# Decoder with experts: the order of the last expert unit, a fourth buffer for its products, and the final normalization shared by two engines

## What was changed

- In the last unit both input rounds come ahead of the output round of unit 14; the two output rounds come last.
- The products between of the last input round (`v == 31`) go to a fourth buffer, `mid_last`, which lies in the input tile of the first pair of batches (`xc[:, 0]`). All other rounds use `v % 3` as before.
- `mv` and `rstd` of the final normalization have their own tiles, one part for each pair. VectorE also computes the bias -mean/std (`fnb`); ScalarE scales the eight rows of the first pair and rows 0 to 2 of the second with it, VectorE rows 3 to 7 of the second.
- The square root of the first pair moves from the output round of unit 14 to that of unit 15; its Newton step (`final_scale(0)`) stands behind the first bank that VectorE weighs in that round.
- The stores follow the new order of rows: two of one batch each, then four of 1, 2, 3 and 2 row tiles.

```diff
@@ -215,10 +215,13 @@
 
     yield "in", 0, 0
     yield "in", 0, 1
-    for n in range(1, UNITS):
+    for n in range(1, UNITS - 1):
         yield "in", n, 0
         yield "out", n - 1, None
         yield "in", n, 1
+    yield "in", UNITS - 1, 0
+    yield "in", UNITS - 1, 1
+    yield "out", UNITS - 2, None
     yield "out", UNITS - 1, None
 
 
@@ -395,6 +398,10 @@
         s5 = [xc[:, 0, n, 2].rearrange("p k n -> p (k n)").bitcast(F32) for n in range(2)]
         s2_own = sb(ctx, "s2", [P, 2, 512])
         s2 = [s2_own[:, n] for n in range(2)]
+        fmv = sb(ctx, "fmv", [P, PAIRS, 2 * TT, 2])
+        frs = sb(ctx, "frs", [P, PAIRS, 2 * TT])
+        fnb = sb(ctx, "fnb", [P, PAIRS, 2 * TT])
+        mid_last = xc[:, 0].rearrange("p h b k n -> p h (b k n)")[:, :, 3 * 1024:3 * 1024 + 7 * 512].rearrange("p h (m n) -> p h m n", m=7)
 
         w_fold = nc.dram_tensor("w_fold", (2, 3, D, F), F32, kind="Internal").ap()
 
@@ -487,7 +494,9 @@
         f_step = sem("f_step")
         f_var = sem("f_var")
         f_rstd = sem("f_rstd")
+        f_bias = sem("f_bias")
         y_ready = sem("y_ready")
+        y_act = sem("y_act")
         y_stored = sem("y_stored")
 
 
@@ -580,6 +589,10 @@
         def wait_mid(eng, n, name):
 
             eng.wait_ge(mid_lo, 7 * (2 * n + 1) + MID_ORDER.index(name) + 1)
+
+        def mid_buffer(v):
+
+            return mid_last if v == 2 * UNITS - 1 else mid16[:, v % 3]
 
         def mid_value(name):
             if name in ("m11", "m21"):
@@ -718,13 +731,14 @@
                     wait_slice(sp, q - 2)
                 load_slice(q)
             y = a["y"].rearrange("(c t p) d -> c p t d", p=P, t=TT)
-            for c in range(B - 1):
-                sp.wait_ge(y_ready, c * TT + TT)
+            for c in range(2):
+                sp.wait_ge(y_act, c * TT + TT)
                 sp.dma_start(y[c], resid[:, c * TT:(c + 1) * TT, :]).then_inc(y_stored, 16)
-            for t in range(TT):
-                sp.wait_ge(y_ready, (B - 1) * TT + (t + 1))
-                sp.dma_start(y[B - 1, :, t], resid[:, (B - 1) * TT + t, :]).then_inc(y_stored, 16)
-            sp.wait_ge(y_stored, 16 * (B - 1 + TT))
+            rows_of = a["y"].rearrange("(g p) d -> p g d", p=P)
+            for t0, t1, done, count_ in ((3, 4, y_ready, 1), (4, 6, y_ready, 3), (0, 3, y_act, 2 * TT + 3), (6, 8, y_ready, 5)):
+                sp.wait_ge(done, count_)
+                sp.dma_start(rows_of[:, 2 * TT + t0:2 * TT + t1], resid[:, 2 * TT + t0:2 * TT + t1, :]).then_inc(y_stored, 16)
+            sp.wait_ge(y_stored, 16 * (2 + 4))
 
 
         @block.gpsimd
@@ -887,7 +901,7 @@
                     i = v * 7 + MID_ORDER.index(name)
                     blk = MID_BLK[name]
                     pool.wait_ge(mid_hi, i + 1)
-                    nc.gpsimd.tensor_tensor(mid16[:, v % 3, 1, blk], mid_value(name), mid16[:, v % 3, 0, blk], ALU.subtract)\
+                    nc.gpsimd.tensor_tensor(mid_buffer(v)[:, 1, blk], mid_value(name), mid_buffer(v)[:, 0, blk], ALU.subtract)\
                         .then_inc(mid_lo, 1)
 
             late = None
@@ -1200,7 +1214,7 @@
                             wait_mid(pe, n, [name for name in MID_ORDER if MID_BLK[name] == M_BLK[m]][0])
                         for t in range(2):
                             ts = slice((2 * x + t) * P, (2 * x + t + 1) * P)
-                            mm = product(banks[:, bank, t * 256:(t + 1) * 256], lambda h, i: mid16[:, (2 * n + i) % 3, h, M_BLK[m], ts],
+                            mm = product(banks[:, bank, t * 256:(t + 1) * 256], lambda h, i: mid_buffer(2 * n + i)[:, h, M_BLK[m], ts],
                                          lambda h, i: wd16[:, h, D_BLK[m], i], 2, first and t == 0, t == 1)
                     mm.then_inc(c_mm, 1)
 
@@ -1412,9 +1426,15 @@
             nc.scalar.activation(rt[:, 5], rt[:, 4], ACT.Exp, scale=-1.0 / 0.1).then_inc(r_act, 1)
             nc.scalar.activation(rt[:, 6], rt[:, 4], ACT.Exp, scale=-1.0 / 0.3).then_inc(r_act, 1)
 
-            def final_norm(p):
+            def final_root(p):
                 act.wait_ge(f_var, (p + 1) * 2 * TT)
-                nc.scalar.activation(rstd[:, :], mv[:, :, 1], ACT.Sqrt, bias=eps[:, 0:1]).then_inc(f_rstd, 1)
+                nc.scalar.activation(frs[:, p], fmv[:, p, :, 1], ACT.Sqrt, bias=eps[:, 0:1]).then_inc(f_rstd, 1)
+
+            def final_rows(p, tiles):
+                act.wait_ge(f_bias, p + 1)
+                for t in tiles:
+                    row = resid[:, p * 2 * TT + t, :]
+                    nc.scalar.activation(row, row, ACT.Identity, bias=fnb[:, p, t:t + 1], scale=frs[:, p, t:t + 1]).then_inc(y_act, 1)
 
             def copy(r, name, x):
 
@@ -1433,7 +1453,7 @@
 
             def mid_high(v, name):
                 act.wait_ge(mid_step, 8 * v + {"m11": 1, "m22": 2, "S3": 4, "S1": 5, "S2": 6, "m21": 7, "S4": 8}[name])
-                scaled(mid16[:, v % 3, 0, MID_BLK[name]], mid_value(name), 1.0).then_inc(mid_hi, 1)
+                scaled(mid_buffer(v)[:, 0, MID_BLK[name]], mid_value(name), 1.0).then_inc(mid_hi, 1)
 
             late = None
             for r, (kind, n, f) in enumerate(C_ROUNDS):
@@ -1449,12 +1469,14 @@
                 if EARLY <= r + 3 < len(SLICES):
                     slice_high(r + 3)
                 if kind == "out":
+                    if n == UNITS - 1:
+                        final_root(0)
                     for x in range(2):
                         copy(r, "C", x)
-                    if n == UNITS - 2:
-                        final_norm(0)
                     if n == UNITS - 1:
-                        final_norm(1)
+                        final_rows(0, range(2 * TT))
+                        final_root(1)
+                        final_rows(1, LAST_ACT)
                     continue
                 v = 2 * n + f
                 act.wait_ge(c_mm, after(r, 2, 0))
@@ -1789,14 +1811,19 @@
                     at = c % 2 * TT + t
                     dve.wait_ge(out_step, 16 * (UNITS - 2 + c // 2 + 1))
                     final.link(nc.vector.bn_stats(stats[:, at, :], resid[:, c * TT + t, :]))
-                    nc.vector.bn_aggr(mv[:, at, :], stats[:, at, :]).then_inc(f_var, 1)
-
-            def final_norm(p):
+                    nc.vector.bn_aggr(fmv[:, c // 2, at, :], stats[:, at, :]).then_inc(f_var, 1)
+
+            def final_scale(p):
+
+                y, t, v = frs[:, p], nwt[:, :], fmv[:, p, :, 1]
                 dve.wait_ge(f_rstd, p + 1)
-                refine(final, 0, 2 * TT)
-                for t in range(2 * TT):
-                    row = resid[:, p * 2 * TT + t, :]
-                    ts_(row, row, mv[:, t, 0:1], rstd[:, t:t + 1], ALU.subtract, ALU.mult).then_inc(y_ready, 1)
+                final.link(nc.vector.reciprocal(y, y))
+                final.link(tt_(t, y, y, ALU.mult))
+                final.link(stt(out=t, in0=v, scalar=EPS, in1=t, op0=ALU.add, op1=ALU.mult))
+                final.link(ts_(t, t, -0.5, 1.5, ALU.mult, ALU.add))
+                final.link(tt_(y, y, t, ALU.mult))
+                final.link(stt(out=fnb[:, p], in0=fmv[:, p, :, 0], scalar=-1.0, in1=y, op0=ALU.mult, op1=ALU.mult))
+                dve.sem_inc(f_bias, 1)
 
             dve.wait_ge(ranks, E)
             weigh()
@@ -1884,6 +1911,8 @@
                         weighed(i, j, x, saved[x])
 
                 weighed_bank(0, 0, 2, "D")
+                if n == UNITS - 1:
+                    final_scale(0)
                 weighed_saved(1, 1, s5, "A", 1)
                 weighed_saved(0, 1, s2, "E", 3)
                 weighed_bank(1, 0, 4, "C")
@@ -1898,8 +1927,6 @@
                         weigh_first()
                     if r == 1:
                         weigh_second()
-                    if r == len(C_ROUNDS) - 2:
-                        final_norm(0)
                 else:
                     add(r, n)
                     if n == UNITS - 2:
@@ -1907,9 +1934,14 @@
                         moments(1)
             moments(2)
             moments(3)
-            final_norm(1)
-
-
+            final_scale(1)
+            for t in LAST_DVE:
+                row = resid[:, 2 * TT + t, :]
+                ts_(row, row, fmv[:, 1, t, 0:1], frs[:, 1, t:t + 1], ALU.subtract, ALU.mult).then_inc(y_ready, 1)
+
+
+LAST_ACT = (0, 1, 2)
+LAST_DVE = (3, 4, 5, 6, 7)
 FREE = 16
 A_NORM = TT + 5
 TOP_STEPS = 1 + 2 * ((TOPK - 1) // 8)
```

## What the kernel has to compute

```python
def _layernorm(x, axis=-1, eps=1e-05):
    m = jnp.mean(x, axis=axis, keepdims=True)
    v = jnp.var(x, axis=axis, keepdims=True)
    return (x - m) / jnp.sqrt(v + eps)

    weights = _router_weights(x, Wr, temperature)
    gate = jnp.einsum('btd,edf->ebtf', x, Wg)
    up = jnp.einsum('btd,edf->ebtf', x, Wu)
    ...
    mid = jax.nn.silu(gate) * up
    out = jnp.einsum('ebtf,efd->ebtd', mid, Wd)
    ...
    return jnp.einsum('bte,ebtd->btd', weights, out)

x = _layernorm(x + _L0_attn_ref(x, ...), axis=-1)
x = _layernorm(x + _L0_xattn_ref(x, ...), axis=-1)
x = _layernorm(x + _L0_ffn_ref(x, ...), axis=-1)
```

## The kernel as it stood

| what | value |
|---|---|
| time, median of 3 runs | 1641.51 us (1632.34 to 1644.31) |
| span of the profiled execution | 1639.8 us |
| TensorE (PE) busy | 1465.8 us, 89% |
| VectorE (DVE) busy | 1194.8 us, 73% |
| ScalarE (ACT) busy | 900.5 us, 55% |
| GpSimd (POOL) busy | 778.2 us, 47% |
| the chain that ended last | PE 67%, DVE 14%, issue 9%, POOL 5%, ACT 4% |
| PE at L1168 (all expert products) in that chain | 48% |
| ACT copies of a 128x512 bank, mean of one | 578 ns |
| PE busy, 1560 to 1580 / 1580 to 1600 / 1600 to 1610 / 1610 to 1620 us | 20.00 / 15.77 / 8.05 / 10.00 us |
| granted TensorE clock in the same stretches | 1.00 / 0.91 / 1.00 / 1.00 |
| DVE busy, 1610 to 1620 / 1620 to 1630 / 1630 to 1640 us | 8.56 / 9.25 / 4.21 us |

### One profiled run, no edit

How to read it: one execution, slowest core, us unless ns; L and a number is a source line. 1 busy time by engine, 2 the same in 40 slices (tenths; PEclk the granted TensorE clock), 3 DMA queues, 4 the chain that set the end, 5 groups by cost and what they waited for, 6 DMA issues and landing times.

```text
span 1639.8 us, 27856 instructions
## 1 busy us (share of the span) xinstructions
PE 1465.8 (89%) x10404; PEld 898.9 (55%) x10404; DVE 1194.8 (73%) x2027; ACT 900.5 (55%) x1448; POOL 778.2 (47%) x693
## 2 busy tenths in 40 slices
PE   6699888897688889587999999999999999999984
PEld 2357666575544444243655665566556665666554
DVE  3777796978359999967776667666766676667657
ACT  3357676765544544554465556555655565556542
POOL 3745261821313314778464456445644564456422
PEclk9899898988589999878999999999999999999997
DMA  9500010003010210120001000100010001000002
GB/s 297 200 27 2 28 53 29 27 28 104 27 52 27 77 52 1 58 72 13 26 27 39 27 27 27 39 27 26 27 39 27 26 27 39 27 27 27 13 1 103
DMA packets 68148, 74.68 MB, mean 46 GB/s; under 512 B 9008, under 2 KB 46512, under 8 KB 66992
## 3 DMA queue, kind: packets, MB, share of 16 engines
q1 hardware_dynamic: 67440, 68.68, 12.9%
q10 hardware_dynamic: 576, 4.19, 0.7%
HBM read 49.66 MB, written 10.49 MB: 37 GB/s over the span
## 4 chain that ended last, share of the span: by engine, by line
PE 67%; DVE 14%; issue 9%; POOL 5%; ACT 4%; SPq 1%; DMA 0%; DVEq 0%; ACTq 0%; POOLq 0%
PE banks L1168 48%; PE banks L913 7%; PE banks L1006 2%; PE banks L1022 2%; PE banks L967 2%; PE banks L984 2%; DVE nmf L1547 2%; ACT pf L1260 1%; DVE wk L1667 1%; DVE top L1671 1%; PE banks L1008 1%; DVE cat L1529 1%; DVE attf L1678 1%; POOL mid L890 1%; POOL xsum L817 1%
## 5 line engine op out<-in xcount | busy, mean ns | idle before, releaser
L1168 PE MATMUL banks<-xc,w 128*128 128x512 f16 x2688 | 588.9, 381 | 15.6 <-ACT banks L1211 15.6
L1168 PEld LDWEIGHTS banks<-xc,w 128*128 128x128 f16 x2688 | 263.8, 98 | 335.3 <-ACT banks L1211 21.3
L1168 PE MATMUL banks<-wd,mid 128*128 128x256 f16 x2688 | 296.5, 273 | 4.7 <-ACT banks L1211 2.8
L1168 PEld LDWEIGHTS banks<-wd,mid 128*128 128x128 f16 x2688 | 262.8, 98 | 39.3 <-ACT banks L1211 3.1
L890 POOL TENSOR_TENSOR mid<-m,mid 128x512 f16<-128x512 f32 x64 | 74.6, 1165 | 315.5 <-ACT mid L1211 315.4
L1211 ACT ACTIVATE banks<-banks 128x512 f32<-128x512 f32 x192 | 108.3, 578 | 186.6 <-PE banks L1168 186.6
L890 POOL TENSOR_TENSOR mid<-msum,mid 128x512 f16<-128x512 f32 x128 | 186.1, 1472 | 0.0
L1492 DVE SCALAR_TENSOR_TENSOR w<-stage,w 128x512 f16<-128x512 f32 (+1 forms) x56 | 62.9, 1163 | 103.7 <-ACT w L1211 103.7
L1211 ACT ACTIVATE mid<-msum 128x512 f16<-128x512 f32 x128 | 81.1, 634 | 86.2 <-DVE msum L1854 30.1
L782 POOL TENSOR_TENSOR plo<-pf,phi 128x1280 f16<-128x1280 f32 x24 | 63.6, 2654 | 118.5 <-ACT phi L1211 118.4
L1547 DVE TENSOR_REDUCE nmf<-banks 128x1 f32<-128x512 f32 (+3 forms) x256 | 107.1, 480 | 10.2 <-PE banks L986 9.7
(11 more groups left out here) (252 smaller groups left out, 2975.0 us busy)
## 6 DMA issues: line engine op xcount, KB each, us to landing
stage<-w_fold SPq DMA_DIRECT2D x24, 256.0 KB, 3.0
stage<-in_Wg SPq DMA_DIRECT2D x24, 256.0 KB, 3.2
stage<-in_Wu SPq DMA_DIRECT2D x24, 256.0 KB, 3.1
stage<-in_Wd SPq DMA_DIRECT2D x24, 256.0 KB, 2.8
vcat<-vnext SPq DMA_DIRECT2D x8, 528.0 KB, 3.5
x_in<-in_x SPq DMA_DIRECT2D x4, 1024.0 KB, 6.4
x_res<-in_x SPq DMA_DIRECT2D x4, 1024.0 KB, 6.3
c_raw<-in_ctx SPq DMA_DIRECT2D x4, 1024.0 KB, 5.5
```

Of the source, the lines that this page charges most:

```text
L1168: mm = nc.tensor.matmul(out, l(x, i), r(y, i), start=start and i == 0 and j == 0, stop=stop and i == k - 1 and j == 2, skip_group_check=True)
```

## Expected

TensorE was taken as the limit until about 1620 us, apart from holes around the last unit, then VectorE's chain of waits. Savings of 4.2 + 1.6 + 1.9 = 7.8 us plus 1.1 us made 8.9 us: 1632.6 us, range 1626 to 1639.

## Timing with the edit

The edit hardly moved the run time (-0.48%).

| | before | changed kernel |
|---|---|---|
| median | 1638.94 us (1632.29 to 1647.47, 20 runs) | 1633.11 us (1620.97 to 1638.51, 20 runs) |
| ratio | 1 | 0.9952, 95% interval 0.9936 to 0.9968 |
| span of the profiled execution | 1639.8 us | 1622.7 us |
| first expert product starts at | 719.89 us | 711.82 us |
| first expert product to the end of the span | 919.9 us | 910.9 us |

The change is worth about 0.5%, 7.9 us by the ratio (1638.94 x 0.0048). The two profiled spans differ by 17.1 us, but 8.1 us of that lie ahead of the first expert product, where both kernels have the same work. The yardstick for all that follows is therefore the time from the first expert product to the end of the span: 919.9 and 910.9 us, 9.0 us apart.

The account below looks back on a forecast made before the run.

Parts of the forecast that it names:

- The hole of 4.23 us: Before the last input half, TensorE idles 4.23 us behind ScalarE's square root; with both input halves first, 4.2 us goes.
- The lower clock behind the hole, 1.6 us: Behind the hole, 60 products take 14.72 us against 12.90 us for 59 undisturbed; about 1.6 us goes.
- The waits for low halves, 1.95 us: The last output round waits 1.80 us for its products' low halves, and 0.15 us more once; 1.9 us goes.
- The moments fit into the last output round: First pair's moments (6.3 us) fit ahead of the last output round's first result for VectorE, 9.4 us into a round.
- The tail, 1.1 us less: Behind the last product, VectorE scales five rows, not eight: 1.4 us less, 0.3 us given back; stores start earlier.
- The rival: input rounds in a row stall as at the start of the stage: Consecutive input halves at the end stall, eat the gain and give 1643 us; held unlikely, no separate chance given.
- VectorE's routing weights: Start of the stage: computing these was a reason given for the 8.06 and 2.70 us waits and against the rival.
- The chances: Whole kernel: faster by over 1% 0.06, within 1% 0.92, slower by over 1% 0.02.

## Afterwards

### Why the prediction was right

The measured median is 1633.11 us; 1632.6 us was forecast, with a range of 1626 to 1639 us. The saving of 8.9 us that the forecast summed up stands beside 9.0 us from the first expert product to the end of the traces, and 7.9 us by the ratio of the runs, 0.9952 with an interval of 0.9936 to 0.9968. (The terms 4.2, 1.6 and 1.9 that it added to 7.8 are 4.23, 1.6 and 1.95 us.) The sum was right, two of its reasons were not. The change held both the moves that were given the credit and those that earned it, so the total came out all the same; that part was luck. The changed kernel with nothing but the square root at its old place gained 2.0 us, not 9.0.

The main cause of the gain: **ScalarE no longer stands for the moments of the first pair of batches while TensorE needs its bank copies.** Every engine works through its list in order. In the kernel before, the square root of the final normalization stood at the end of the second-last output round, ScalarE idled 11.89 us in front of it, and TensorE idled 4.23 us until the copies behind it came. With the square root alone put back to its old place in the changed kernel, 7.0 of the 9.0 us were lost again. Step by step:

- *The hole of 4.23 us goes.* Right, but the prediction gave the credit to the order of the rounds ("with both input halves first"), and that was wrong. With the old order put back and the square root left at its new place, the kernel took 912.8 us from the first expert product to the end, against 910.9 us for the changed kernel and 919.9 us for the one before: no hole. With the new order kept and only the square root put back, it took 917.9 us, with a hole of 4.17 us in the last output round. The place of the square root is worth 7.0 us in the new order and 6.3 us in the old one (919.9 - 912.8, less 0.8 us of the tail); the order is worth 1.9 us once the square root stands late.
- *The lower clock behind the hole, 1.6 us.* Right: the 84 products of that round took 5.34 + 14.72 = 20.06 us before and 18.29 us where the hole was gone, 1.8 us. The granted clock was 0.50 (1.2 GHz) for about 3 us after the hole. With the square root put back in the new order it was 0.50 for over 5 us after a hole of nearly the same length, 4.17 us, and cost 2.8 us. So the idle time alone did not fix this term.
- *The waits for low halves, 1.95 us.* Right, and this is what the order and the fourth buffer bring: GpSimd makes those halves during another output round. With the old order put back, the wait of 1.80 us came back.
- *The moments fit into the last output round.* Right, by 0.67 us: they were done at 1594.48, and VectorE took its first result of that round at 1595.15.
- *The tail, 1.1 us less, because VectorE scales five rows and not eight.* The size was near, 0.8 us (19.2 us after the last product before, 18.4 us after), the cause was wrong. With all eight rows back on VectorE and the stores cut as in the changed kernel (1, 2, 3 and 2 row tiles) the tail was 18.4 us: the three rows on ScalarE bring nothing, and the cut of the stores brings all of it. The last 2 MB are written at 310 to 420 GB/s most of the time and set the end; with 1 MB of them left out it came 2.0 us sooner. The first of these stores now waits for one row and not for four: it was issued 10.8 us after the last product instead of 11.9, and a dip in the rate right behind it takes some 0.3 us back.
- *The rival: input rounds in a row stall as at the start of the stage (8.06 and 2.70 us).* It was rightly held unlikely: in the changed kernel three input rounds, 252 products, ran in 54.55 us without a hole. But the reason given, VectorE's routing weights, was not the main one: in the changed kernel VectorE stood idle for 5.17 us after the first part of them, before its first operation for the expert products, and for 5.34 us after the second. What held TensorE up was ScalarE, which stood for GpSimd's block differences of the input, again with the bank copies behind it. With the last differences moved to VectorE, although that engine then had more to do, the stage took 906.2 us instead of 910.9 us; placed so that ScalarE stood for them in the middle of the next round, 907.6 us, with a wait of 4.30 us there; split and placed later in ScalarE's list, 902.9 us. A wait of 3.2 us at the third round stays in that version, where VectorE is late; how much of it a better split would remove stays open.

The chances were set right too: by the interval of the ratio the change is faster by 0.3 to 0.6%, inside 1%.

A version that beats both kernels came out of this: the split differences together with the moments of three of the last eight row tiles on ScalarE took 900.5 us from the first expert product to the end, 19.4 us less than before and 10.4 us less than the change, and 0.9860 of the time before (interval 0.9818 to 0.9902).

### What to carry to other kernels

On an engine that works in order, an operation that must wait belongs behind everything that others need from that engine meanwhile: look in the timeline for a long idle time of a lightly loaded engine (11.89 us before one 0.30 us square root) and read what stands behind it. Before giving work at the end to another engine, check whether the last stores already fill the DMA engines; if so only the time of the first store and the bytes count. To credit a change that has two parts, put back each alone: here the order, which the change was named for, brought 1.9 us, the late square root 7.0 us.

### What the runs showed of the hardware that was not expected

- The scatter of the same kernel (1620.97 to 1638.51 us) does not seem to lie in the expert stage, whose traces agree within 0.1 us where the work is the same. In the profiles of kernels with the same work ahead of it, the first expert product started between 711.4 and 725.6 us. In the stretch from 50 to 100 us the granted clock was 0.93 in the profiles where it started between 711.4 and 715.0 us, 0.83 where it started at 716.6, 716.7 and 719.9 us, and 0.69 to 0.73 where it started between 720.4 and 725.6 us, with one exception (0.90 and 721.7 us). That the clock there makes the scatter is not shown. Comparing traces from the first expert product on brought differences of a microsecond into reach that the medians of 20 runs can't show.
- VectorE's `tensor_tensor` of two 128x512 f32 tiles in SBUF took 0.68 or 0.69 us unless it started inside an operation of GpSimd; then it ended 0.54 to 0.55 us after that operation, however long that was, in each of the nearly 100 cases of every trace: 1.65 us beside operations of 1.67 us, 4.44 us beside one of 4.57 us. The Trainium skill, page "GPSIMD Engine Reference", section "1. Specifications", says that GpSimd's interfaces to SBUF are shared with VectorE and that they contend when VectorE reads two SBUF inputs; the trace agrees.
- A hole's length alone does not tell what it costs in clock. Behind holes of TensorE of 3.04 to 3.20 us near the start of the stage, 60 products took 13.12, 14.81 and 16.07 us in three of the kernels, behind 4.23 us 14.72 us.
- An accumulated output on ScalarE is an instruction of its own of 0.19 us, which starts 0.52 us after a pass of 0.61 us over 128x512 has started and overlaps with its end and with the next pass. The passes followed each other every 0.61 us (sum) and 0.71 us (squares), so mean and variance of one tile took ScalarE 1.3 us against 0.79 us on VectorE.
- Loading the table for the square root took 1.28 us, and no load followed between the square root and the scaling of rows with `Identity`.
